# The order of small matrix products in a fused attention and expert kernel: four groups of 32 output rows take turns from product to product

### What is the reference?

```python
pattern  = einsum('bsid,bsjd->bsij', conj(qa), ka)         # 8 x 8 per token, complex
scores   = abs(pattern * exp(1j * w[c, 1, :])) ** 2 * SCALING
probs    = softmax(scores, axis=-1)
weighted = einsum('bsij,bsjd->bsid', sqrt(probs + 1e-12), vq)   # then abs, weighted sum over the circuits
```

### What does the change do?

The same products are made with the same operands into the same places. In the pattern the loop over `n4` (the group of 32 output rows) becomes the inner one. Before, products alternated between groups 0 and 1 in the first half and between 2 and 3 in the second; now they go 0, 1, 2, 3, and each half fills one half of the bank's columns in all four groups. In the weighing, eight products in a row went to one group `q`; now two do (the two halves `h` of the contraction rows), and then the next group follows.

```diff
-                for n in range(half * P // 2, (half + 1) * P // 2):
-                    n4, n1 = 2 * (n // 64) + n % 2, n % 64 // 2
-                    ins = t.matmul(bank[6][32 * n4:32 * n4 + 32, n1 * 16:n1 * 16 + 16],
-                                   kbd[:, :, :, n].rearrange("p s h -> p s h"), qs[:, :, :, n],
-                                   start=True, stop=True)
+                for n1 in range(half * NP // 2, (half + 1) * NP // 2):
+                    for n4 in range(N4):
+                        n = 64 * (n4 // 2) + 2 * n1 + n4 % 2
+                        ins = t.matmul(bank[6][32 * n4:32 * n4 + 32, n1 * 16:n1 * 16 + 16],
+                                       kbd[:, :, :, n].rearrange("p s h -> p s h"), qs[:, :, :, n],
+                                       start=True, stop=True)
...
-                for n in range(16):
+                for slot, q in itertools.product(range(4), range(4)):
                     for h in range(2):
-                        q, slot, n1, bk = n // 4, n % 4, 16 * r + n, QUARTERS[2 * r + h][1]
+                        n1, bk = 16 * r + 4 * q + slot, QUARTERS[2 * r + h][1]
                         out = bank[bk][32 * q:32 * q + 32, :].rearrange("p (d e t) -> p e t d", d=D, e=4)
                         ins = t.matmul(out[:, slot], am[64 * h:64 * h + 64, n1, :, :].rearrange("p c i -> p (c i)"),
                                        vbd[64 * h:64 * h + 64, n1, :, :], start=True, stop=True)
```

More of the change, by code:

```diff
@@ L1 @@
+import itertools
 from contextlib import ExitStack
```

### What does the profiler show before the change?

One profiled execution on the slowest core, in us unless ns is written; L12 is line 12 of the kernel. 1 busy time (PEld: TensorE's weight loads), 2 busy tenths in 40 slices (PEclk: granted clock), 3 DMA queues, 4 the chain that ended last, 5 costly groups with the idle time before them and its releaser, 6 DMA issues.

```text
span 536.9 us, 12133 instructions
## 1 busy us (share of the span) xinstructions
PE 427.2 (80%) x3688; PEld 348.9 (65%) x3689; DVE 361.2 (67%) x1008; ACT 267.2 (50%) x483; POOL 302.2 (56%) x364
## 2 busy tenths in 40 slices
PE   4494698799988885957317879999999999999930
PEld 2242654684676355846117769999999999997520
DVE  5877136686679797976942864888666666666832
ACT  4882247458645753024104457777665656563200
POOL 8750211023100057777777777777777774777874
PEclk9798579859975898658656899999999999999975
DMA  7289928958780139157995347776777776754142
GB/s 196 46 321 272 290 54 276 145 144 309 203 100 2 40 90 234 66 101 197 305 287 206 112 156 220 230 227 213 229 228 231 231 222 216 226 179 151 46 108 58
DMA packets 107996, 96.20 MB, mean 179 GB/s; under 512 B 34482, under 2 KB 82866, under 8 KB 107954
## 3 DMA queue, kind: packets, MB, share of 16 engines
q1 hardware_dynamic: 94290, 61.95, 43.9%
q0 software_dynamic: 12800, 33.57, 19.0%
q10 hardware_dynamic: 864, 0.14, 0.2%
HBM read 44.25 MB, written 51.38 MB: 178 GB/s over the span
## 4 chain that ended last, share of the span: by engine, by line
PE 50%; POOL 13%; DVE 12%; DMA 11%; issue 7%; ACT 3%; SPq 2%; ACTq 0%; POOLq 0%; DVEq 0%
PE bank L645 14%; POOL slot_rows L98 12%; PE bank L665 10%; PE bank L626 5%; PE bank L656 5%; PE bank L1757 4%; DMA kbd<-k_strips 3%; DMA vbd<-slot_rows,rows 3%; PE bank L1737 2%; POOL vbd L426 2%; PE bank L1741 2%; PE bank L1745 1%; PE bank L1742 1%; PE bank L1744 1%; DMA k_strips<-wall 1%
## 5 line engine op out<-in xcount | busy, mean ns | idle before, releaser
L98 POOL DMA_INDIRECT slot_rows<-xn,rows x128 | 129.5, 1011 | 85.1 <-DVE rows L1291 46.3
L426 POOL DMA_INDIRECT vbd<-slot_rows,rows x128 | 127.5, 996 | 44.8 <-issue 28.0
L645 PE MATMUL bank<-wall,amp 128*128 x512 | 90.7, 322 | 6.9 <-DVE sh_hid L511 4.2
L645 PEld LDWEIGHTS bank<-wall,amp 128*128 128x128 f32 x512 | 79.2, 196 | 8.2 <-issue 8.1
L665 PE MATMUL bank<-wall,amp 88*128 x512 | 68.3, 277 | 0.5 <-DVE qs L517 0.5
L511 DVE TENSOR_TENSOR sh_hid<-ex,bank 128x176 f32<-128x176 f32 x128 | 42.2, 335 | 38.0 <-ACT ex L446 31.6
L665 PEld LDWEIGHTS bank<-wall,amp 88*128 88x128 f32 x512 | 63.0, 194 | 1.3 <-issue 1.2
L931 POOL DMA_DIRECT2D slot_rows<-pos x32 | 17.2, 545 | 81.8 <-ACT wall L1534 52.3
L437 ACT ACTIVATE amp<-bank 128x512 f32<-128x512 f32 x64 | 38.1, 596 | 37.9 <-PE bank L626 37.9
L1757 PE MATMUL bank<-qs,kbd 128*32 128x16 f32 x1024 | 47.1, 249 | 10.6 <-DMA kbd<-k_strips 8.9
L1757 PEld LDWEIGHTS bank<-qs,kbd 128*32 128x32 f32 x1024 | 46.6, 206 | 13.2 <-DMA kbd<-k_strips 9.9
(11 more groups left out here) (273 smaller groups left out, 701.1 us busy)
## 6 DMA issues: line engine op xcount, KB each, us to landing
slot_rows<-pos POOLq DMA_DIRECT2D x32, 512.0 KB, 5.8
kbd<-slot_rows SPq DMA_DIRECT2D x64, 256.0 KB, 3.5
slot_rows<-qs SPq DMA_DIRECT2D x64, 256.0 KB, 2.4
wall<-in_wpack SPq DMA_DIRECT2D x22, 256.0 KB
q_strips<-wall SPq DMA_DIRECT2D x16, 256.0 KB
qs<-q_strips SPq DMA_DIRECT2D x16, 256.0 KB
k_strips<-wall SPq DMA_DIRECT2D x8, 256.0 KB, 3.8
kbd<-k_strips SPq DMA_DIRECT2D x16, 128.0 KB, 6.6
```

Source lines behind the costliest of these rows:

```text
L98: g.indirect_dma_start(out=slots_d[m // 2][:, :], out_offset=at_k, in_=xn2[:, i, :], in_offset=None)\
L426: nc.gpsimd.indirect_dma_start(out=back[:, m % BACK, :], out_offset=None, in_=slots_d[q // 2][:, :], in_offset=at_k).then_inc(back_in[m % ...
L645: ins = t.matmul(bank[bk + n // 2][:, n % 2 * 2 * NI:(n % 2 + 1) * 2 * NI], slot_xT[:, r4 % 2, n * P:(n + 1) * P], up_cols[:, :, bass.ds(a ...
```

### How long did it take before?

| | |
|---|---|
| median of 3 runs | 539.94 us (539.49 to 544.89) |
| profiled execution, own time | 538.64 us |
| its span in the trace | 536.9 us |
| mean granted TensorE clock | 0.855 |
| PE busy | 427.2 us (80%) |
| POOL busy | 302.2 us (56%) |
| pattern, `L1757`: records, busy | 1024, 47.1 us |
| weighing, `L1815`: records, busy | 512, 20.2 us |

### What was predicted before the run?

One chain from PE's in-order stages through routing and POOL's scatters to the expert products sets the end; common issue bounds the pattern. 512 records x 2 ns = 1.0 us; 539.94 - 1.0 = 538.9 us, range 531 to 542.

### What happened to the run time?

The kernel now needs 4.1% more time.

| | before | changed |
|---|---|---|
| median | 541.48 us (533.82 to 547.71, 10 runs) | 560.88 us (558.51 to 563.51, 10 runs) |
| ratio | | 1.0408, interval [1.0361, 1.0456] |
| span of the profiled execution | 536.9 us | 557.7 us |
| mean granted TensorE clock | 0.855 | 0.826 |
| pattern on PE, busy | 47.1 us | 40.9 us |

The forecast was 538.9 us with a range of 531 to 542. The ratios are those of the fast runs, so they can differ a little from the ratio of the medians beside them, which take in all runs. The changed lines moved: the pattern is `L1759` (was `L1757`), the weighing `L1817` (was `L1815`), lines above the pattern have a number one higher than they did (`L1064` was `L1063`).

The account below looks back on a forecast made before the run.

Parts of the forecast that it names:

- the pattern keeps its pace: Pattern products (L1757): stay near 47 ns a record, with 2 ns allowed off each of 512 records, 1.0 us.
- the engine's common issue: Pattern on PE: a record waits for issue common to all groups, not for its own group; taken as the bound.
- sums that reach all four groups in blocks: Sums at L1789: four records in a row per group, 16 in 1.11 us, 69 ns each; read as groups overlapping well.
- slower needs a cost at each change of group: Pattern on PE: 5 ns on 512 records is 2.6 us, giving 542.5 us; chance 0.07 of slower by over 1%.
- only two stages count: Pattern in its first two stages stands on the chain in full, 512 records; the third stage's chain runs through DVE.
- The fourth pattern: Last pattern on PE: lies beside POOL's scatters, so its records were left out of the 512 counted.
- the weighing hardly counts: Weighing (L1815), 2.48 us for 64 records: any saving is taken up by PE's wait for kbd's load until 104.39 us.

### Why was the prediction wrong?

The changed kernel took 560.88 us against 541.48 us, ratio 1.0408; the forecast was 538.9 us, no change within 1%. The main cause of the loss: while the pattern's products take turns over four groups of output rows, single instructions of VectorE and ScalarE that run beside them take about 5 us in place of 0.6 to 2 us, and one of them, held up, lets transfers go so late that they meet others. With only the pattern in the new order the kernel took 561.29 us (556.68 to 567.13) against 539.46 us; with only the weighing in it, 539.38 us. With the pattern in the new order only in its first stage, where the two engines are idle, it took 539.71 us against 541.12 us.

**That the pattern keeps its pace, bound by the engine's common issue.** The forecast took the 47 ns a record of the old order as a limit that more groups would not lift. This step failed. The records came at 40 ns in the second stage, and in the first, where VectorE and ScalarE stood idle, at 41 and 34 ns in place of 45 and 47 ns. The changed kernel's pattern lost 6.2 us of busy time. The evidence that I took for it, sums that reach all four groups in blocks at 69 ns a record, could not show a limit at 47 ns, and the weighing's 34 ns a record in the same trace (4.37 us for 128) spoke against one. The Trainium skill, in "TensorE: Matmul & The Clock Gate", Part 3, says that small products placed in different tiles of the array run concurrently, and lists a speedup for three column tiles. By that section four groups would beat two, and the traces agree: with four groups and the columns read in the old sequence a record took 26.6 ns in the first half of the first stage, with two groups and the same sequence 45 ns.

**That slower needs a cost at each change of group.** This is the step that put the range wrong: a slower kernel was given one way, a price on PE itself of 5 ns a record, and what the other engines pay was put at nothing without a reason. The price fell on these neighbours: one VectorE operation on 128x512 took 5.59 us beside the pattern and 0.69 us after it, one ScalarE square of a PSUM bank 5.57 us and then 0.63 us. A reduction and a square that touch SBUF alone were held up too (5.85 us in place of 2.02 us, 5.06 us in place of 2.06 us), so access to PSUM cannot be the whole of it. The trace of before gave the warning: a reduction that takes 1.00 us elsewhere in it took 2.80 us beside the old pattern. I never asked what ran beside the lines that got denser.

The Trainium skill, in "SBUF — State Buffer", section "Who interferes with whom", says that "PE and ACT never wait on anyone." By that rule the ScalarE square that touches SBUF alone would have kept the 1.48 us that it takes with no pattern beside it. The traces here differ: it took 5.06 us beside the four-group pattern and 2.06 us beside the two-group one, and the measurement decides.

**That only two stages count, as the third runs through VectorE.** The forecast left out the third stage, where the chain of waits goes through VectorE and not through the pattern. This was read the wrong way round. A chain through VectorE beside the pattern is exactly what a hold-up lengthens. From the start of the third stage's pattern to its circuits' product the kernel before took 21.5 us and the changed one 25.7 us. The fourth pattern, which I put beside the scatters and so off the path, also delayed its successors: the output product behind it was 4.8 us later still than the pattern's start had been. In the changed kernel the chain reaches the experts through the queue that loads their weights, and not through the scatters; it does so too in the kernel with the new order in the first stage alone, which lost nothing, so that is not where the loss comes from.

**That the trip of data through DRAM stays what it was.** The prediction did not name this. ScalarE squares release the first six of eleven writes of zeros to the slot rows (512 KB each). One of these squares took 5.09 us, so the six writes went out at 119.26 us in place of 114.88 us, 5.4 us ahead of `y` in place of 8.7 us, and the trip of `y` to DRAM and back took 15.6 us in place of 7.9 us. With the zeros issued 11 us earlier the trip took 7.3 us and the changed kernel 551.31 us, while the kernel before did not gain from it (ratio 1.0008). So of the 19.4 us between the medians, 9.6 us hang on this meeting, and the ratio falls from 1.0408 to 1.0213. By the starts in that trace the rest comes around the third and the fourth pattern, where VectorE and ScalarE work beside them: 4.5 us more than before between the third pattern and its circuits' product, 2.8 us more from there to the fourth pattern, and 5.0 us more between that and the output product behind it. That it is the hold-ups there is read from the traces; no run takes them away one by one. A part of the changed kernel's loss in the third stage is the clock: in the stretch from 190 to 200 us, behind 5.0 us in which PE waited for VectorE, the granted clock was 0.51 (1.2 GHz), and the first two pairs of the next step's products took 1.87 and 1.71 us in place of 0.94 and 0.86 us.

**That the weighing hardly counts.** This held: its second round of a chunk went from 2.48 to 1.16 us, the wait for the load of `kbd` took it up, and with only the weighing changed the ratio was 1.0002.

Open: what TensorE, VectorE and ScalarE share that is used up. Two kernels changed one thing each, and put results in other rows than they should. With four groups but the columns read in the old sequence the longest hold-ups were 2.6 to 4.0 us and the kernel took 546.98 us against 539.46 us; with two groups and the new sequence the ScalarE squares of a bank took 0.8 to 1.3 us and the kernel 542.61 us. So hold-ups of over 5 us came only with four groups and the changed sequence together, and four groups alone gave shorter ones; a part of that is that they last as long as the products beside them, whose half takes 3.7 to 4.5 us in the one kernel and 5.2 to 5.5 us in the other. With four groups and the old sequence `y` took 15.6 us as well, 7.8 us more than before, which is as much as that kernel's whole loss of 7.5 us; so the price of its hold-ups by themselves stays open. Four groups are not enough by themselves: the weighing in its new order uses four groups at 18 ns a record, and the VectorE operations beside it took 2.18 us as before. The two-group patterns hold up some work too, one reduction of VectorE above all (2.80 us in the kernel before, 4.32 us in the kernel with the new order in the first stage alone, which lost nothing by it, and 1.00 us by itself). Whether it is the number of groups or the rate of the records was not separated, as no two-group pattern ran faster than 43 ns a record. The rate alone does not order the four-group kernels: at 29 to 35 ns a record the longest hold-ups were 2.6 to 4.0 us, at 40 to 43 ns over 5 us. Nor was it tried whether the reads or the writes of the neighbours are what waits.

### What carries over to other kernels?

Before making a stretch of small products denser, list what runs on the other engines beside it and whether the chain of waits goes through them; look there for instructions that already take longer than their like elsewhere. Try the dense order where TensorE is alone, and keep the slower one where the chain belongs to a neighbour; here the first of these cost nothing, but its gain was not certain (ratio 0.9975, interval 0.9943 to 1.0007). When an engine is delayed by a few microseconds, look for the transfers that it releases and for what they will meet.

### What did the runs show of the hardware that was not expected?

- Products of 128 rows, 32 output rows and 16 columns came at 43 to 48 ns a record with two groups in turn. With four groups they came at 34 and 41 ns with VectorE and ScalarE idle and 35 to 43 ns beside them in the changed order, and at 25 and 27 ns and then 26 to 35 ns with the operand columns in sequence. The granted clock was 0.50, 1.2 GHz, in the changed kernel's stretches at 58, 65 and 112 us. In the kernel with the columns in sequence it was 0.51 in the 3.7 us at 26.6 ns and 1.00 in a later half at 28.6 ns, so the faster clock did not make the records come sooner.
- The hold-up is not shared evenly: one long instruction can last as long as the whole half of the pattern (5.57 us beside 5.54 us), while short operations on VectorE go through at 0.4 to 1.4 us in the same stretch.
- Eleven writes of 512 KB in two bursts lengthened a 256 KB store and load through DRAM from 7.9 to 15.6 us, once the first burst went out 5.4 us ahead of the store in place of 8.7 us. In the kernel with the columns in sequence it was 5.5 us, and 15.6 us again.
